# Expert stage of a vision-tower layer: the gelu high parts move to GpSimd, and the second product is summed in quarters

## The edit

Ten of the sixteen high parts are made by GpSimd from a gelu in SBUF (five buffers). For the other six, gelu is written back into its PSUM bank, and ScalarE makes the high part and VectorE the low part from there. VectorE makes no high part. z uses six banks (five in turn, the sixth for one chunk) and runs four chunks ahead. The second product is accumulated in quarters of the chunks (two experts, four tiles) in two banks in turn, and each quarter is weighed in one instruction. GpSimd adds the quarters up as they come, closes a quad behind the first high parts of the next, and one DMA stores a quad.

```diff
-SPARE = 4
-DVE_HIGH = [0, 4, 7, 9, 13]
-ACT_HIGH = [e for e in range(CHUNKS) if e not in DVE_HIGH]
+ZBANK = [0, 1, 2, 3, 4, 0, 1, 2, 3, 4, 5, 0, 1, 2, 3, 4]
+SPARE = 6
+BACK = [min(d for d in range(1, CHUNKS + 1) if ZBANK[e - d] == ZBANK[e]) for e in range(CHUNKS)]
+POOLED = [1, 2, 4, 5, 7, 9, 10, 12, 13, 15]
+DIRECT = [e for e in range(CHUNKS) if e not in POOLED]
+GBUF = 5
+PART = 4
+PARTS = CHUNKS // PART
...
-                for h in range(2):
-                    sp.wait_ge(o_done, 2 * j + h + 1)
-                    src = ofin[:, h * 2 * D:(h + 1) * 2 * D].rearrange("p (t d) -> p t d", t=2)
-                    sp.dma_start(out[bass.ds(j * QUAD + 2 * h, 2), :, :].rearrange("t p d -> p t d"), src)\
-                      .then_inc(o_out[h], 16)
...
+                sp.wait_ge(o_done, j + 1)
+                sp.dma_start(out[bass.ds(j * QUAD, QUAD), :, :].rearrange("t p d -> p t d"),
+                             ofin.rearrange("p (t d) -> p t d", t=QUAD)).then_inc(o_out, 16)
+            sp.wait_ge(o_out, 16 + 16 * QUADS)
...
+            def gelu_high(j, e):
+                pool.wait_ge(y_prod, CHUNKS + j * CHUNKS + e - BACK[e] + 1)
+                alone(pool, z_act, j * CHUNKS + e + 1)
+                pool.tensor_scalar(ghi[:, gbuf(e)], gelu[:, gslot(e)], cols["sg"], None, ALU.mult).then_inc(g_poolhi, 1)
+
+            def part(k):
+                return ycomb[:, k * QTOK:(k + 1) * QTOK]
+
+            def add_part(j, k):
+                pool.wait_ge(d_dve, 2 + j * PARTS + k + 1)
+                if k > 1:
+                    pool.wait_ge(d_pool, PARTS + j * PARTS + k - 1)
+                pool.tensor_tensor(part(0), part(0), part(k), ALU.add).then_inc(d_pool, 1)
+
+            def finish(j):
+                pool.wait_ge(d_pool, PARTS + j * PARTS + PARTS - 1)
+                pool.wait_ge(o_out, 16 * j + 16)
+                pairs = part(0).rearrange("p (t e d) -> p t e d", t=QUAD, e=2)
+                total = ofin.rearrange("p (t d) -> p t d", t=QUAD)
+                pool.tensor_tensor(total, pairs[:, :, 0, :], pairs[:, :, 1, :], ALU.add).then_inc(d_pool, 1)
+                pool.wait_ge(d_pool, PARTS + j * PARTS + PARTS)
+                pool.tensor_tensor(ofin, ofin, h2all[:, bass.ds(j * QUAD * D, QUAD * D)], ALU.add).then_inc(o_done, 1)
+
+            def body(j, behind):
+                for e in POOLED:
+                    gelu_high(j, e)
+                    if behind and e == 2:
+                        add_part(j - 1, 3)
+                        finish(j - 1)
+                    if e == 10:
+                        add_part(j, 1)
+                    if e == 15:
+                        add_part(j, 2)
...
-            def gelu_of(n, e):
-                act.wait_ge(z_done, n + 1)
-                act.wait_ge(g_lo, n + 1)
-                act.activation(gelu[:, buf(e)], bank[e % SPARE][:, :], ACT.Gelu, scale=cols["isz"],
-                               bias=eb1[:, e:e + 1]).then_inc(z_act, 1)
-
-            def gelu_high(n, e):
-                act.wait_ge(z_act, SPARE + n + 1)
-                act.wait_ge(y_prod, n + 1)
-                act.activation(ghi[:, buf(e)], gelu[:, buf(e)], ACT.Copy, scale=cols["sg"]).then_inc(g_hi, 1)
+
+            def gelu_of(j, e):
+                act.wait_ge(z_done, j * CHUNKS + e + 1)
+                if e in POOLED:
+                    i = POOLED.index(e)
+                    before = POOLED[i - GBUF] + (0 if i >= GBUF else -CHUNKS)
+                    act.wait_ge(g_lo, CHUNKS + j * CHUNKS + before + 1)
+                    dst = gelu[:, gslot(e)]
+                else:
+                    dst = bank[ZBANK[e]][:, :]
+                act.activation(dst, bank[ZBANK[e]][:, :], ACT.Gelu, scale=cols["isz"], bias=eb1[:, e:e + 1])\
+                   .then_inc(z_act, 1)
+
+            def gelu_high(j, e):
+                act.wait_ge(z_act, j * CHUNKS + e + 1)
+                act.wait_ge(y_prod, CHUNKS + j * CHUNKS + e - BACK[e] + 1)
+                act.activation(ghi[:, gbuf(e)], bank[ZBANK[e]][:, :], ACT.Copy, scale=cols["sg"]).then_inc(g_hi, 1)
...
             def gelu_low(j, e):
-                n = j * CHUNKS + e
-                v.wait_ge(y_prod, n + 1)
-                if e in DVE_HIGH:
-                    k = j * len(DVE_HIGH) + DVE_HIGH.index(e) + 1
-                    v.wait_ge(z_act, SPARE + n + 1)
-                    v.tensor_scalar(ghi[:, buf(e)], gelu[:, buf(e)], c["sg"], None, ALU.mult).then_inc(g_dvehi, 1)
-                    v.wait_ge(g_dvehi, k)
+                if e in POOLED:
+                    v.wait_ge(g_poolhi, j * len(POOLED) + POOLED.index(e) + 1)
+                    src = gelu[:, gslot(e)]
                 else:
-                    v.wait_ge(g_hi, j * len(ACT_HIGH) + ACT_HIGH.index(e) + 1)
-                v.scalar_tensor_tensor(glo[:, buf(e)], gelu[:, buf(e)], c["sg"], ghi[:, buf(e)],
-                                       ALU.mult, ALU.subtract).then_inc(g_lo, 1)
...
+                    v.wait_ge(g_hi, j * len(DIRECT) + DIRECT.index(e) + 1)
+                    src = bank[ZBANK[e]][:, :]
+                v.scalar_tensor_tensor(glo[:, gbuf(e)], src, c["sg"], ghi[:, gbuf(e)], ALU.mult, ALU.subtract)\
+                 .then_inc(g_lo, 1)
+
+            def weigh(j, k):
+
+                v.wait_ge(y_prod, CHUNKS + j * CHUNKS + (k + 1) * PART)
+                v.wait_ge(d_pool, j * PARTS + (k if k > 0 else PARTS))
+                dst = ycomb[:, k * QTOK:(k + 1) * QTOK].rearrange("p (t e d) -> p t e d", t=QUAD, e=2)
+                src = bank[6 + k % 2][:, :].rearrange("p (t e d) -> p t e d", t=QUAD, e=2)
+                w = wds[:, bass.ds(j * QUAD * E, QUAD * E)].rearrange("p (t e) -> p t e", e=E)[:, :, 2 * k:2 * k + 2]
+                v.tensor_tensor(dst, src, w.unsqueeze(3).broadcast_to([P, QUAD, 2, D]), ALU.mult).then_inc(d_dve, 1)
 
             def body(j, behind):
                 for e in range(CHUNKS):
                     gelu_low(j, e)
-                    if behind and e in (2, 3):
-                        weigh(j - 1, 1, e - 2, e)
-                    if e in (10, 11):
-                        weigh(j, 0, e - 10, e - 10)
+                    if behind and e == 1:
+                        weigh(j - 1, PARTS - 1)
+                    if e in (5, 9, 13):
+                        weigh(j, e // PART - 1)
...
             def z_product(j, e):
 
-                pe.wait_ge(z_act, j * CHUNKS + e + 1)
                 for w in (w1hi, w1lo):
-                    mm = pe.matmul(bank[e % SPARE][:, :], w[:, e * P:(e + 1) * P], xn2t[:, bass.ds(j * QTOK, QTOK)],
+                    mm = pe.matmul(bank[ZBANK[e]][:, :], w[:, e * P:(e + 1) * P], xn2t[:, bass.ds(j * QTOK, QTOK)],
                                    start=(w is w1hi), stop=(w is w1lo))
                 mm.then_inc(z_done, 1)
 
             def y_product(j, e):
 
...
-                pe.wait_ge(g_lo, SPARE + j * CHUNKS + e + 1)
-                half, expert = e // E, e // 2 % (E // 2)
-                if e % E == 0:
-                    pe.wait_ge(y_used, 2 * j + half + 1)
+                pe.wait_ge(g_lo, CHUNKS + j * CHUNKS + e + 1)
+                part, expert = e // PART, e // 2 % 2
+                if e % PART == 0:
+                    pe.wait_ge(d_dve, j * PARTS + part + 1)
                 for t in range(QUAD):
...
-            AHEAD = 3
+            AHEAD = 4
```

More of the change, by code:

```diff
@@ L222, in build @@
         wdt = again(2 * TILE, E * E)
-        osum = again(QUAD * D)
         ofin = again(QUAD * D)
@@ L227, in build @@
         at = attention_at
-        gelu = again(SPARE * QTOK)
+        gelu = again(GBUF * QTOK)
         ghi = again(SPARE * QTOK // 2).bitcast(F16)
@@ L316, in build, with gbuf, gslot @@
         g_hi = sem("g_hi")
-        g_dvehi = sem("g_dvehi")
+        g_poolhi = sem("g_poolhi")
         g_lo = sem("g_lo")
         y_prod = sem("y_prod")
-        y_used = sem("y_used")
         d_dve = sem("d_dve")
-        y_summed = sem("y_summed")
         d_pool = sem("d_pool")
         o_done = sem("o_done")
-        o_out = [sem("o_out_a"), sem("o_out_b")]
+        o_out = sem("o_out")
         block = ctx.enter_context(nc.Block())
+        def gbuf(e):
+            return slice(ZBANK[e] * QTOK, (ZBANK[e] + 1) * QTOK)
+        def gslot(e):
+            i = POOLED.index(e) % GBUF
+            return slice(i * QTOK, (i + 1) * QTOK)
         def alone(eng, semaphore, value):
@@ L403, in _ @@
             with sp.Fori(0, QUADS) as j:
-                for h in range(2):
-                    sp.wait_ge(o_done, 2 * j + h + 1)
-                    src = ofin[:, h * 2 * D:(h + 1) * 2 * D].rearrange("p (t d) -> p t d", t=2)
-                    sp.dma_start(out[bass.ds(j * QUAD + 2 * h, 2), :, :].rearrange("t p d -> p t d"), src)\
-                      .then_inc(o_out[h], 16)
-            sp.wait_ge(o_out[0], 16 + 16 * QUADS)
-            sp.wait_ge(o_out[1], 16 + 16 * QUADS)
+                sp.wait_ge(o_done, j + 1)
```

(68 more changed lines are left out.)

## What the kernel has to compute

```python
def _L0_ffn_ref(x, Wg, bg, W1, b1, W2, b2):
    TOP_K = 2
    B, L, D = x.shape                      # 128, 64, 64
    E = W1.shape[0]                        # 8 experts, H = 256
    xf = x.reshape(-1, D)
    gate_logits = xf @ Wg + bg
    top_w, top_i = jax.lax.top_k(gate_logits, TOP_K)
    top_w = jax.nn.softmax(top_w, axis=-1)
    w_dense = jnp.sum(jax.nn.one_hot(top_i, E, dtype=xf.dtype) * top_w[..., None], axis=1)
    out = jnp.zeros_like(xf)
    for e in range(E):
        h = jax.nn.gelu(xf @ W1[e] + b1[e], approximate=False)
        out = out + w_dense[:, e:e + 1] * (h @ W2[e] + b2[e])
    return out.reshape(B, L, D)

h = _L0_tok_ref(x, ...)                    # three graph-convolution layers, mean over 75 nodes
h = h + _L0_attn_ref(_layernorm(h, axis=-1), ...)
h = h + _L0_ffn_ref(_layernorm(h, axis=-1), ...)
```

## Where the time went without the edit

| | before |
|---|---|
| median of 3 runs | 3001.51 us (2999.19 to 3002.7) |
| profiled execution | 3001.53 us, span 2999.7 us |
| TensorE busy | 2768.9 us (92%) |
| VectorE busy | 2725.8 us (91%) |
| ScalarE busy | 2544.5 us (85%) |
| GpSimd busy | 1960.2 us (65%) |

### One profiled run, no edit

How to read it: one execution, slowest core, us unless ns; L and a number is a source line. 1 busy time by engine, 2 the same in 40 slices (tenths; PEclk the granted TensorE clock), 3 DMA queues, 4 the chain that set the end, 5 groups by cost and what they waited for, 6 DMA issues and landing times.

```text
span 2999.7 us, 98993 instructions
## 1 busy us (share of the span) xinstructions
PE 2768.9 (92%) x29427; PEld 2230.8 (74%) x29427; DVE 2725.8 (91%) x5408; ACT 2544.5 (85%) x6077; POOL 1960.2 (65%) x2216
## 2 busy tenths in 40 slices
PE   0999999999999999999999999999999698777776
PEld 0888888888888888888888888888888577533333
DVE  6999999999999999999999999999999756478887
ACT  0999999999999999999999999999999321187886
POOL 0778887887888788878887888887888300023223
PEclk9999999999999999999999999999999655588888
DMA  6000000000000000000000000000000000000000
GB/s 136 11 10 10 10 10 10 10 10 10 10 10 10 10 10 10 10 10 10 10 10 10 10 10 10 10 10 10 10 10 10 2 0 0 0 4 6 6 5 7
DMA packets 149710, 34.61 MB, mean 12 GB/s; under 512 B 147982, under 2 KB 148494, under 8 KB 148814
## 3 DMA queue, kind: packets, MB, share of 16 engines
q1 hardware_dynamic: 149692, 34.40, 6.1%
HBM read 9.94 MB, written 2.10 MB: 4 GB/s over the span
## 4 chain that ended last, share of the span: by engine, by line
PE 81%; issue 10%; POOL 4%; DVE 3%; DMA 1%; SPq 1%; POOLq 0%; ACT 0%; DVEq 0%; ACTq 0%
PE bank L1059 38%; PE bank L1075 27%; PE bank L1047 10%; POOL xs L478 3%; PE bank L1041 1%; DMA xs<-in_x 1%; PE bank L1165 1%; PE bank L1153 1%; PE bank L1148 1%; PE bank L1158 1%; DVE xs L862 1%; PE bank L1204 1%; PE bank L1144 1%; SPq L365 0%; DVE xs L865 0%
## 5 line engine op out<-in xcount | busy, mean ns | idle before, releaser
L418 POOL TENSOR_TENSOR ptlo<-pt,pthi 128x375 f16<-128x375 f32 x1640 | 1458.7, 900 | 475.1 <-ACT pthi L504 475.0
L1059 PE MATMUL bank<-ablklo,h0hi 125*128 125x150 f16 (+1 forms) x4920 | 1168.9, 238 | 0.0
L1059 PE MATMUL bank<-ablkhi,h0hi 125*128 125x150 f16 (+1 forms) x4920 | 1132.3, 241 | 0.9 <-DVE h0lo L740 0.9
L1059 PE MATMUL bank<-ablkhi,h0lo 125*128 125x150 f16 (+1 forms) x4920 | 1128.5, 239 | 0.0
L740 DVE SCALAR_TENSOR_TENSOR h0lo<-bank,h0hi 125x384 f16<-125x384 f32 x1640 | 906.9, 553 | 68.0 <-ACT h0hi L499 13.5
L504 ACT ACTIVATE pt<-bank 128x375 f32<-128x375 f32 x1640 | 801.7, 489 | 75.7 <-PE bank L1059 3.5
L499 ACT ACTIVATE h0hi<-bank 125x384 f16<-125x384 f32 x1640 | 827.6, 505 | 7.3 <-PE bank L1047 7.3
L504 ACT ACTIVATE pthi<-bank 128x375 f16<-128x375 f32 x1640 | 798.9, 487 | 0.0
L753 DVE SCALAR_TENSOR_TENSOR q<-bank,col,abar 128x375 f32<-128x375 f32 x1230 | 739.4, 601 | 1.1 <-PE bank L1075 0.9
L1047 PEld LDWEIGHTS bank<-w0b,yt 72*128 72x128 f16 x4920 | 400.2, 100 | 230.1 <-DMA yt<-ylo 70.8
L764 DVE TENSOR_REDUCE hbar<-q 128x750 f32 (+1 forms) x615 | 568.4, 924 | 0.2
(11 more groups left out here) (198 smaller groups left out, 2672.1 us busy)
## 6 DMA issues: line engine op xcount, KB each, us to landing
yt<-yhi SPq DMA_DIRECT2D x820, 8.8 KB
yt<-ylo SPq DMA_DIRECT2D x820, 8.8 KB
xs<-in_x SPq DMA_DIRECT2D x10, 720.7 KB, 21.0
xcur<-xs SPq DMA_DIRECT2D x205, 35.2 KB, 2.2
out<-xs SPq DMA_DIRECT2D x32, 64.0 KB, 1.7
ew<-in_ew SPq DMA_DIRECT2D x3, 512.0 KB
bn1row<-in_bn1t SPq DMA_DIRECT2D x1, 320.0 KB, 3.5
bn2row<-in_bn2t SPq DMA_DIRECT2D x1, 160.0 KB, 4.8
```

What stands on the lines that cost most here:

```text
L418: pool.tensor_tensor(ptlo[:, s % PBUF, :], pt[:, s % PBUF, :], pthi[:, s % PBUF, :], ALU.subtract)\
L1059: mm = pe.matmul(bank[2 + s % 2][:, c0:c0 + width], h[:, s % HBUF, b * C:(b + 1) * C], a[0:BLOCK, ABASE[b]:ABASE[b] + width], start=first, ...
```

## Forecast, written ahead of the run

GpSimd's turns with VectorE's low parts were the limit: 14.0 us plus ten low parts of 0.75 us, expected 21 us a quad instead of 22.8. Saving 16 x 1.8 = 29 us gave 2972 us, range 2935 to 3006.

## Timing with the edit

The edit cost 1.2% of the run time.

The changed kernel takes 3036.52 us (median of 4 runs, 3034.84 to 3038.49) against 3001.18 us before: a ratio of 1.0118, 95% interval 1.0101 to 1.0136. It is slower by 35 us, and outside the predicted range.

The account below looks back on a forecast made before the run.

Parts of the forecast that it names:

- the price of the scaling: Expert stage, GpSimd: each of ten added scalings priced at 0.75 us, like its plain copy of that size.
- the adds: Expert stage, GpSimd: per quad three adds of 512 columns (1.48 us) and two of 256 (1.03 us).
- strongest way to the other side: Expert stage: scaling costs 1.1 us, closing adds delay next quad; quad 24 us, kernel 3020 us; slower chance 0.18.
- the turns: Expert stage: ten SBUF low parts of 0.75 us alternate with GpSimd's 14.0 us, giving 21.5 us or somewhat less.
- which engine becomes the limit: Expert stage: GpSimd's turns set the pace at 21 us a quad; VectorE would need only 15 us undisturbed.
- the named rival: Expert stage: scaling at 1.1 us plus closing adds; 24 us a quad, 3020 us; slower chance 0.18.
- the closing adds: Quad boundary in the expert stage: adds hold back the next quad's high parts; part of the 24 us case.
- The gain that was forecast: Expert stage: 1.8 us saved on each of 16 quads, 29 us in all.

Follow-up runs that it names:

- run 1640: Not a follow-up run: the text says GpSimd had run (executed) 1640 + 410 TENSOR_TENSOR instructions in the token stage.

## Afterwards

### Why the prediction was wrong

**Main cause.** The change makes GpSimd the limit of the expert stage. Its scaling (the multiplication that turns 128x512 of f32 gelu into the f16 high part) takes 1.57 us alone and 1.67 us in place. Ten of them, with 4.5 us of 512-column adds and 1.4 us of 256-column adds, make about 22.5 us for each quad of 512 tokens, and with 2 us of idle gaps the quad takes 24.6 us where it took 22.7 before: 31 us over the 16 quads. A one-time delay before GpSimd's first scaling adds 5 us. With a plain copy to f16 in place of the scaling (0.73 us each), everything else as changed, the kernel took 2960.73 us, 76 us less than the changed kernel and 1.4% less than the kernel before; with only half of the columns in each scaling it took 2975.15 us.

**The step that failed: the price of the scaling.** The prediction took it at 0.75 us, from a plain copy of the same columns that GpSimd makes in another stage, and so put GpSimd's work at 14.0 us a quad. Put in GpSimd's idle time, that copy took 0.61 us, also to f16, and the scaling 1.57 us, with a constant factor 1.54. So it is the scaling operation that costs, not the output type and not the column operand. This term of the sum was short by 10 x 0.9 = 9 us a quad; the adds, 6.5 us in the sum, measured 6.0. The prediction had named a dearer scaling as its strongest way to the other side, at 1.1 us and 3020 us; it was 1.67 us and 3036.5.

**Half right: the turns.** A low part is what VectorE makes from gelu and high part; ten of the sixteen read both from SBUF. The prediction let each of these wait for GpSimd and GpSimd for it, and added their whole 7.5 us to GpSimd's work. With every low part made to read its first operand from PSUM, the kernel took 2988.35 us and the quad shrank from 24.6 to 21.4 us, so turns cost 3.2 us in the changed kernel, not 7.5. Beside an add of 1.26 us a low part took 1.75 us, as if it waited for the add's end. Beside a scaling it took 1.17 us and the scaling still 1.55 us, so those two overlap in part; where the two began within 0.02 us of each other, the low part kept its 0.73 us and the scaling took 2.11:

```profile
2861.43 4.64 POOL L479 TENSOR_SCALAR xs<-xs,col 128x512 f16<-128x512 f32 x3
2863.03 1.17 DVE L1025 SCALAR_TENSOR_TENSOR xs<-xs,col 128x512 f16<-128x512 f32 x1 [3.84 <-POOL xs L479]
2864.57 1.17 DVE L1025 SCALAR_TENSOR_TENSOR xs<-xs,col 128x512 f16<-128x512 f32 x1 [0.37 <-POOL xs L479]
...
2868.55 2.11 POOL L479 TENSOR_SCALAR xs<-xs,col 128x512 f16<-128x512 f32 x1 [0.23 <-ACT xs L620]
2868.57 0.73 DVE L1025 SCALAR_TENSOR_TENSOR xs<-xs,col 128x512 f16<-128x512 f32 x1
...
2870.63 1.26 POOL L488 TENSOR_TENSOR xs<-xs 128x512 f32<-128x512 f32 x1
2870.69 1.75 DVE L1025 SCALAR_TENSOR_TENSOR xs<-xs,col 128x512 f16<-128x512 f32 x1 [0.79 <-POOL xs L479]
```

These lines are the timeline of the changed kernel (L479 is the scaling, L1025 the low part, L488 an add): three scalings of 1.55 us back to back, with two low parts inside the second and third, then a scaling and a low part that begin together, and then an add with a low part behind it. The Trainium skill, "SBUF — State Buffer", section "Summary: rules for kernel authors", says that of a VectorE instruction with two SBUF inputs and a GpSimd instruction that reads SBUF, the second to issue is blocked until the first ends; the low part beside the add agrees (1.75 us), the two inside scalings don't: they ended 0.3 us before the scaling that had started ahead of them.

The two errors pull opposite ways. With the scaling at its measured 1.57 us, the prediction's own sum would have been 15.7 + 6.5 + 7.5 = 29.7 us a quad, 5 us more than the changed kernel took. That the prediction missed by no more than 65 us is partly luck.

Taken away alone, the turns gave 48 us and the scaling's extra length 76. Both together were not tried, so whether the two gains add up is open.

**Right, but not for its reason: which engine becomes the limit.** The prediction said that GpSimd would, and VectorE no longer. GpSimd was busy 91% of a steady window of 234 us in the stage, and VectorE's waits at its low parts ended with GpSimd's scaling (71.5 us of 234). But it became the limit by the price that the prediction had missed: with the copy, at about the price that it had assumed and with low parts still reading SBUF twice, GpSimd was busy for only 66% of the same window and VectorE for 80%.

**Open in the named rival: the closing adds.** The prediction feared that the adds which close a quad hold back the next quad's high parts. They do: once a quad VectorE waits 3.83 us for the scaling behind them. They are not what made the kernel slower by themselves: with five chunks on GpSimd instead of ten and the adds behind the same chunks, it took 2960.65 us, and the wait was still there with 2.45 us. With the copy it was 2.84 us. No run moved the adds, so what this wait costs is not shown. In the changed kernel GpSimd's idle time, 2.2 us a quad, is the most that another order of its work could win there as long as GpSimd is the limit.

**Missing from the sum: the one-time delay.** GpSimd's first scaling began 7.2 us after its gelu. With extra scalings in GpSimd's idle time ahead of the stage, the delay fell on them and the kernel took 3031.27 us, 5 us less.

**What the rest of the change was worth.** With five scalings on GpSimd, and the six banks, the quarters and the freed VectorE as changed, the kernel is 1.3% faster than before. The gain that was forecast was there (40 us, for 29 forecast); the ten scalings took it and more. How much of it belongs to the banks, to the quarters and to the gelu kept in PSUM was not tried.

### What to carry to other kernels

Price an operation on an engine by a row of the same operation on that engine, not of one that moves the same bytes: here GpSimd's scaling took 2.6 times as long as its copy, and three times VectorE's scaling (1.57 against 0.52 us). Before moving work to an engine with idle time, add up its whole period with the new work, its waits included; here GpSimd at 91%, with in-order waits, had no room left. Turns between two engines for the same memory took 3.2 us of a quad where one of them was the limit; what they cost where both have slack was not measured.

### What the runs showed of the hardware

- GpSimd's scaling of 128x512 f32 to f16 took 1.57 us and half of it 0.92 us at the median, its copy 0.61 us; VectorE made the same scaling in 0.52 us in the kernel before. The Trainium skill, "GPSIMD Engine Reference", section "Engine selection", calls one-input operations there roughly line-rate. The copy is not far from VectorE's 0.52 us; the scaling, also with one input, took three times as long and does not agree.
- The first scaling on GpSimd began 6.9 to 7.2 us late, in the changed kernel 6.8 us behind a pair of MODIFY_POOL_CONFIG of 11 ns. With copies in place of the scalings, the same pair and a delay of 7.16 us came before the first add of the stage, although GpSimd had run 1640 + 410 TENSOR_TENSOR in the token stage, and the copies came without a pair. So the delay goes with the pair, not with the first use of an operation. The kernel before has the pair at the top of every quad, where GpSimd waits some 14 us for VectorE anyway. What brings the pair about was not tried; in the changed kernel a PARTITION_ALL_REDUCE, with a pair of its own, lies between the token stage and this one. Instructions put into idle time took the delay off the critical path and gained 5 us. The same page, section "Instruction dispatch", gives about 6 us for loading code at the first call of a freshly loaded kernel; the size here, 6.8 to 7.2 us, is a little above that.
